# Laying out the first group of a residual attention kernel anew on one Trainium2 core

### What is the reference?

```python
q = split_heads(x @ Wq + bq)
k = split_heads(x @ Wk + bk)
v = split_heads(x @ Wv + bv)
scores = einsum('bhqd,bhkd->bhqk', q, k) / sqrt(64)
scores = scores + beta * adj
scores = where(adj > 0, scores, -9e15)
out = einsum('bhqk,bhkd->bhqd', softmax(scores), v)
out = layernorm(x + out)          # no gain, no bias, eps 1e-5
```

### What does the change do?

The places of the raw pieces are permuted: q and k pieces of pairs 0 to 2 lie in 0 to 5, Wv's in 6 to 11, and those of pairs 3 to 5 in 12 to 17. ScalarE rounds and GpSimd splits Wv's six pieces two at a time in stages 2, 3 and 4; before, four were done ahead of stage 0 and two in stage 1. TensorE's spread of the other pairs' maxima stands ahead of the first group instead of behind its first projection, the spread of pair 0's maxima and the fourth graph's transposes stand earlier. q and k pieces of pairs 3 to 5 are rounded and split a stage earlier, behind k's eviction. VectorE's pieces of work for the weights, the next x and its transposes stand in a function of their own, behind k's eviction and ahead of the turning of probabilities.

```diff
--- before.py
+++ after.py
@@ -321,14 +321,17 @@
 
         def slot(w, n):
 
-            return n if w == W_V else C + 2 * n + (w - 1)
+
+            if w == W_V:
+                return C + n
+            return 2 * n + (w - 1) + (C if n >= C // 2 else 0)
 
         def split_nth(w, n):
 
-            return slot(w, n) - C + 1
-
-
-        V_ORDER = [1, 2, 0, 3, 4, 5]
+            return 2 * n + (w - 1) + 1
+
+
+        V_ORDER = [4, 5, 0, 1, 2, 3]
 
         def x_all_ps(i):
 
@@ -436,7 +439,7 @@
 
                 if first:
 
-                    sp.wait_ge(w_split, 4)
+                    sp.wait_ge(wv_split, C)
                 else:
                     wait_alone(sp, y_stored, i.count(16, 0))
                 sp.dma_start(y[1 - i.parity], x_g[i.next().index()]).then_inc(y_loaded, 16)
@@ -452,8 +455,6 @@
                       .then_inc(p_written, 16)
                 wait_alone(sp, p_is_turned, stages(i, hp) - 1)
                 wait_alone(sp, p_written, i.count(PAIRS * 64, hp * 64 + 64))
-                if i is START and hp == 0:
-                    wait_alone(sp, wv_split, 4)
                 sp.dma_start(p_mixed.rearrange("p j h g b -> p (j h g b)"),
                              p_moved.rearrange("j r a n -> (j r) (a n)")).then_inc(p_loaded, 16)
 
@@ -552,11 +553,11 @@
                             add_to_y(*summed, half)
                     if k_ahead:
                         qk_rest(i, hp, 1)
+                    if 2 <= hp < PAIRS - 1 and first:
+                        for nth in range(2 * hp - 4, 2 * hp - 2):
+                            v_piece_rest(nth)
                     if 1 <= hp < 3 and first:
                         fill_y(i, range(2 * hp - 2, 2 * hp))
-                    if hp == 1 and first:
-                        for nth in range(4, C):
-                            v_piece_rest(nth)
                     if turned:
                         for half in range(2):
                             pT_rest(*turned, half)
@@ -582,8 +583,6 @@
             pool.tensor_copy(ident_b[:, :], ident[:, :]).then_inc(pool_set, 1)
             for c in range(C):
                 first_x_rest(c)
-            for nth in range(4):
-                v_piece_rest(nth)
             pool.wait_ge(small_loaded, 64)
             each_group(pool, group)
             for hp in range(PAIRS - 3, PAIRS):
@@ -714,8 +713,6 @@
                     for tile in V_TILES[hp]:
                         project_v(i, tile)
                 project(i, hp, 0, first)
-                if hp == 0 and first:
-                    spread_w(OTHERS_SCALED - 3, range(2))
                 if hp == PAIRS - 1 and first:
 
                     pe.wait_ge(wv_split, C)
@@ -745,13 +742,14 @@
             project_first_v(1, [0])
             spread_x(START)
             transpose_first_x(2)
+            transpose_first_x(3)
             project_first_v(1, [1])
-            transpose_first_x(3)
+            spread_w(PAIR_0_SCALED - 3, range(4))
             project_first_v(2, [0])
-            spread_w(PAIR_0_SCALED - 3, range(4))
             project_first_v(2, [1])
             project_first_v(3, [0])
             project_first_v(3, [1])
+            spread_w(OTHERS_SCALED - 3, range(2))
             each_group(pe, group)
             for half in range(2):
                 transpose_late(PAIRS - 2, half)
@@ -859,13 +857,7 @@
                 if not first:
                     for tile in V_TILES[hp]:
                         v_rounded(i, tile)
-                if 2 <= hp < PAIRS - 1 and first:
-                    round_piece(W_Q, hp + 1)
-                    round_piece(W_K, hp + 1)
-                if hp == 3 and first:
-
-                    act.wait_ge(w_split, 8)
-                if not last:
+                if not last and not first:
                     for c in X_CHUNKS[hp]:
                         x_chunk_rounded(i.next(), c)
                 if hp == 3 and not first:
@@ -878,6 +870,8 @@
                 qk_rounded(i, hp, 0)
                 if early:
                     qk_rounded(i, hp, 1)
+                    round_piece(W_Q, 3)
+                    round_piece(W_K, 3)
                 if scored:
                     for half in range(2):
                         exps(*scored, half)
@@ -886,9 +880,19 @@
                 if hp == 0 and first:
                     round_piece(W_Q, 2)
                     round_piece(W_K, 2)
-                if hp == 1 and first:
-                    for nth in range(4, C):
-                        round_v_piece(V_ORDER[nth])
+                if first:
+                    if hp == 3:
+
+                        act.wait_ge(w_split, 8)
+                        act.wait_ge(wv_split, 2)
+                    for c in X_CHUNKS[hp]:
+                        x_chunk_rounded(i.next(), c)
+                    if 2 <= hp < 4:
+                        round_piece(W_Q, hp + 2)
+                        round_piece(W_K, hp + 2)
+                    if 2 <= hp < PAIRS - 1:
+                        for nth in range(2 * hp - 4, 2 * hp - 2):
+                            round_v_piece(V_ORDER[nth])
                 if turned:
                     for half in range(2):
                         pT_hi_of(*turned, half)
@@ -907,22 +911,18 @@
             first_x_scaled(0)
             first_x_scaled(1)
             v_rounded(START, FIRST_V[3])
-            first_x_scaled(2)
-            first_x_scaled(3)
-            v_rounded(START, FIRST_V[4])
             round_piece(W_Q, 0)
             round_piece(W_K, 0)
+            first_x_scaled(2)
+            v_rounded(START, FIRST_V[4])
+            first_x_scaled(3)
             first_x_scaled(4)
+            v_rounded(START, FIRST_V[5])
             first_x_scaled(5)
-            v_rounded(START, FIRST_V[5])
             for n in range(6, 8):
                 v_rounded(START, FIRST_V[n])
-            for nth in range(2):
-                round_v_piece(V_ORDER[nth])
             round_piece(W_Q, 1)
             round_piece(W_K, 1)
-            for nth in range(2, 4):
-                round_v_piece(V_ORDER[nth])
             each_group(act, group)
             for half in range(2):
                 late_hi_of(PAIRS - 2, half)
@@ -1191,11 +1191,36 @@
                     done = dve.tensor_scalar(rows, rows, moments[:, g, 0:1], rstd[:, g:g + 1], ALU.subtract, ALU.mult)
                 return done
 
+            def first_group_more(hp):
+
+                after = START.next()
+                if hp == 1:
+                    split_piece(W_Q, 3)
+                    split_piece(W_K, 3)
+                    x_tops(after, [2, 3])
+                    x_power(after)
+                if hp == 2:
+                    dve.wait_ge(x_spread, 2)
+                    x_scale_of(after)
+                    for c in X_TURNS[hp]:
+                        turn_x(after, c)
+                if 2 <= hp < 4:
+                    split_piece(W_Q, hp + 2)
+                    split_piece(W_K, hp + 2)
+                if hp > 2:
+                    for c in X_TURNS[hp]:
+                        turn_x(after, c)
+                    for c in X_CHUNKS[hp]:
+                        x_chunk_rest(after, c)
+                if hp == 0:
+                    split_piece(W_Q, 2)
+                    split_piece(W_K, 2)
+
             def stage(i, hp, first, last):
                 scored, turned, summed = (stage_before(i, hp, n, first) for n in (1, 2, 3))
                 if hp == 0 and not first:
                     y_stats(i.before(), 0)
-                if hp == 1 and not first and not last:
+                if hp == 1 and not last and not first:
                     dve.wait_ge(x_loaded, i.count(64, 64))
                     x_tops(i.next(), range(2))
                 if not first:
@@ -1232,30 +1257,17 @@
                 qk_out(i, hp, 0)
                 if early:
                     qk_out(i, hp, 1)
-                    dve.wait_ge(wv_split, 2)
                 if scored:
                     mask_scores(*scored, 0)
                     mask_scores(*scored, 1)
-                if first and 2 <= hp < PAIRS - 1:
-                    split_piece(W_Q, hp + 1)
-                    split_piece(W_K, hp + 1)
-                if hp == 2 and first:
-                    dve.wait_ge(x_spread, 2)
-                    x_scale_of(i.next())
                 if summed:
                     attn_out(*summed, 0, i.next() if hp == 2 and not last else None)
                     attn_out(*summed, 1)
                 if k_ahead and not early:
                     qk_out(i, hp, 1)
-                if hp == 0 and first:
-                    split_piece(W_Q, 2)
-                    split_piece(W_K, 2)
-                if hp == 1 and first:
-                    x_tops(i.next(), [3])
-                    x_power(i.next())
+                if first:
+                    first_group_more(hp)
                 if turned:
-                    if first and hp == 2:
-                        dve.wait_ge(wv_split, C)
```

(18 more changed lines are left out.)

### Where does the old version spend its time?

The page is one execution under the profiler, slowest core; times in us unless marked ns, Lnnn a source line. Parts: engine busy times, 40 slices in busy tenths (PEclk is TensorE's granted clock), DMA queues, the critical chain, the costliest instruction groups (busy, mean ns, idle before and its releaser), DMA issues.

```text
span 2618.0 us, 63117 instructions
## 1 busy us (share of the span) xinstructions
PE 2577.0 (98%) x20763; PEld 1394.1 (53%) x20763; DVE 2062.9 (79%) x6451; ACT 1390.4 (53%) x3302; POOL 1390.0 (53%) x1304
## 2 busy tenths in 40 slices
PE   8899999999999999999999999999999999999997
PEld 4455555555555555555555555555555555555554
DVE  7887778877787877787877878777878777887866
ACT  4555555555455555455554555554555555555544
POOL 3555554555545555545555445555455555455553
PEclk9999999999999999999999999999999999999998
DMA  7445555445555445554455554455544555544542
GB/s 195 97 125 150 157 150 148 117 132 152 156 158 133 121 144 157 158 146 124 127 150 158 150 152 109 135 158 157 149 130 124 152 154 153 148 110 139 150 130 98
DMA packets 581735, 370.14 MB, mean 141 GB/s; under 512 B 400128, under 2 KB 523008, under 8 KB 581440
## 3 DMA queue, kind: packets, MB, share of 16 engines
q1 hardware_dynamic: 581264, 365.77, 50.4%
q0 software_dynamic: 176, 0.40, 0.1%
HBM read 216.14 MB, written 149.95 MB: 140 GB/s over the span
## 4 chain that ended last, share of the span: by engine, by line
PE 95%; DVE 3%; POOL 1%; ACT 1%; issue 0%; DMA 0%; SPq 0%; DVEq 0%; POOLq 0%; ACTq 0%
PE proj_ps L606 18%; PE proj_ps L607 18%; PE proj_ps L608 18%; PE proj_ps L639 9%; PE proj_ps L640 9%; PE proj_ps L641 9%; PE score_ps L654 6%; PE attn_ps L701 2%; PE attn_ps L703 2%; PE attn_ps L702 2%; PE proj_ps L622 1%; DVE w_lo L945 0%; DVE w_raw L1148 0%; DVE w_max L940 0%; POOL w_raw L541 0%
## 5 line engine op out<-in xcount | busy, mean ns | idle before, releaser
L527 POOL TENSOR_TENSOR q_lo<-qk,q_hi 128x512 f16<-128x512 f32 x192 | 222.2, 1157 | 693.9 <-ACT q_hi L789 693.8
L541 POOL TENSOR_TENSOR w_raw<-w_raw 128x512 f16<-128x512 f32 x380 | 432.9, 1161 | 201.5 <-ACT w_raw L840 201.5
L832 ACT ACTIVATE w_raw<-w_raw,lifted 128x128 f32<-128x128 f32 x1536 | 490.7, 390 | 12.4
L1148 DVE CUSTOM_DVE_ANT_0 w_raw<-score_ps,mask,s_back 128x128 f32<-128x128 f32 x1536 | 431.4, 345 | 39.2 <-PE score_ps L654 34.3
L789 ACT ACTIVATE q_hi<-qk 128x512 f16<-128x512 f32 x192 | 121.0, 630 | 632.7 <-DVE qk L1113 632.7
L606 PE MATMUL proj_ps<-xT_even,w_hi 128*128 128x512 f16 x1152 | 439.4, 381 | 4.8 <-DVE w_lo L945 4.8
L607 PE MATMUL proj_ps<-xT_even,w_hi 128*128 128x512 f16 x1152 | 439.1, 381 | 0.0
L608 PE MATMUL proj_ps<-xT_even,w_lo 128*128 128x512 f16 x1152 | 438.9, 381 | 0.0
L606 PE MATMUL proj_ps<-w_raw,w_hi 128*128 128x512 f16 x1152 | 436.7, 379 | 0.0
L608 PE MATMUL proj_ps<-w_raw,w_lo 128*128 128x512 f16 x1152 | 436.6, 379 | 0.0
L607 PE MATMUL proj_ps<-w_raw,w_hi 128*128 128x512 f16 x1152 | 436.5, 379 | 0.0
(11 more groups left out here) (132 smaller groups left out, 5274.4 us busy)
## 6 DMA issues: line engine op xcount, KB each, us to landing
p_moved<-w_raw SPq DMA_DIRECT2D x760, 128.0 KB, 2.3
w_raw<-p_moved SPq DMA_DIRECT2D x190, 512.0 KB, 3.3
x_in<-in_x_dram SPq DMA_DIRECT2D x128, 384.0 KB, 6.2
y_even<-in_x_dram SPq DMA_DIRECT2D x16, 1536.0 KB, 8.0
w_raw<-in_x_dram SPq DMA_DIRECT2D x16, 1536.0 KB, 7.1
out_dram<-y_even SPq DMA_DIRECT2D x16, 1536.0 KB, 8.5
out_dram<-w_raw SPq DMA_DIRECT2D x15, 1536.0 KB, 8.3
adj_in<-in_adj_dram SPq DMA_DIRECT2D x32, 256.0 KB, 3.7
```

The lines of the kernel that those rows point to most:

```text
L527: pool.tensor_tensor(lo[:, hp % 2, :], qk32[:, is_k, :], hi[:, hp % 2, :], ALU.subtract).then_inc(qk_ready, 1)
L541: pool.tensor_tensor(lo, p_turned[:, :, half, :, :], hi, ALU.subtract).then_inc(pT_split, 1)
L832: done = act.activation(probs_of(i, hp, half, g), probs_of(i, hp, half, g), ACT.Exp, bias=lifted[:, at:at + 1], scale=-1.0)
L1148: done = dve.tensor_tensor_reduce(probs_of(i, hp, half, g), score_ps[half][:, rows].rearrange("p (j b) -> p j b", b=BLOCK), mask[:, i.pari ...
```

### What were the times without the change?

| | |
|---|---|
| median of three runs | 2619.39 us |
| the profiled execution's own time | 2619.76 us |
| its span | 2618.0 us |
| granted TensorE clock, mean | 0.994 |
| TensorE busy | 2577.0 us, 98% |
| VectorE busy | 2062.9 us, 79% |
| ScalarE busy | 1390.4 us, 53% |
| GpSimd busy | 1390.0 us, 53% |

### Did it help?

Change in run time: +0.62%.

The changed kernel takes 2635.84 us (median of four runs, 2633.88 to 2636.49) against 2619.47 us of four runs of the kernel before: 16.4 us slower, ratio 1.0062 with a 95% interval of 1.0045 to 1.008. Its profiled execution has a span of 2634.4 us. TensorE's busy time went from 2577.0 to 2580.9 us, so 3.9 us of the 16.4 are matmuls that ran at a lower clock, and 12.5 us are waits.

A forecast was written before the change was run, and what follows sets the result against it. TensorE was taken to bound the kernel; -8 -3.5 +2.5 us at the start and about +12 in stages 3 to 5 made some 3 us slower than 2619.47, so 2622.5 us was predicted, range 2613 to 2630.

The forecast's parts named there:

- The early part: Up to the first scores: VectorE's waits filled, constants some 8 us sooner, first scores at 58 us instead of 66.
- The wait of 3.5 us for split weights: TensorE's one wait for a split weight between 44 and 135 us, 3.49 us, was to go.
- the sum: -8 -3.5 +2.5 us at the start and about +12 in stages 3 to 5: some 3 us slower.
- The waits for attention: First attention near 86 instead of 90 us, then about 5 us lost in the next stage and 4 after.
- about +12 in stages 3 to 5: First group's loss: Wv's rounding (4 x 0.83 us) and splits (3.3), weights' rounding (1.75), between k and turned probabilities.
- the worse part: In three stages ScalarE rounds two Wv pieces (4 x 0.83 us), GpSimd splits them (3.3 us), before the turned probabilities.
- The wait for the spread of x: Next group's maxima and power come after two more splits on VectorE: some 3 us of waiting instead of 0.7.
- The other side: Wv's pieces taken in gaps, attention waits unchanged, early 8 us kept: 2611 us; chance 0.2 for faster by over 0.2%.
- its own steps: First attention near 86 instead of 90 us, then about 5 us lost in the next stage, 4 after.

### Why was the prediction wrong?

**The main cause.** The kernel became 16.4 us slower because, in stages 1 to 5 of the first group, work for the weights and the next x (rounding and splits of weights, the next x's scale, transposes and chunks) was moved on VectorE and ScalarE to behind the eviction of k, the copy of k's projection out of TensorE's accumulators. With that order alone put back the kernel took 2620.9 us beside 2619.3 of the kernel before; with Wv's pieces alone put back it still took 2631.3 us. With both put back, so that only the work ahead of the first group and the places of the raw pieces stayed changed, it took 2613.3 us, 6.0 less than before. On top of that kernel the order costs 18.0 us and the late pieces of Wv 7.6 us (22.4 together).

**The mechanism.** In the first group a loop runs from k's eviction over the turning on VectorE, the rounding on ScalarE and the split on GpSimd to TensorE's attention, and behind the attention stands the next projection of k. What VectorE does ahead of k's eviction it does while TensorE projects; what it does behind it lengthens the loop, and it then idles until k comes. In stages 2, 3 and 4 the turning starts 5.5, 8.7 and 3.8 us after k's eviction in the changed kernel, and 0.7 us after it each time in the kernel before: 15.9 us more in all. From 60 to 135 us VectorE waited 2.9 us for projections in the kernel before and 13.7 in the changed one:

```profile
DVE qk L1113 <- PE proj_ps L608: 2.9, 2, 1.6
DVE qk L1113 <- PE proj_ps L607: 13.7, 4, 5.3
```

Putting the turning ahead of all moved work in stages 2 to 4 brought the waits for attention from 8.9 and 7.4 us to at most 0.7 and the time to 2623.0 us, with no work taken out. That kernel also had GpSimd's filling of y behind the first turned probabilities and TensorE's wait for Wv's last piece behind the last projection of k, so a part of its gain is theirs. 9.2 us of waiting then stood ahead of group 1, as VectorE and ScalarE were behind by then: the turning is not the only thing that the moved work holds up.

**The early part was forecast nearly rightly.** The prediction had the first scores at 58 us instead of 66; they start at 58.33, and the third scores 8.2 us sooner (it had 9). The wait of 3.5 us for split weights went, as said. With Wv's pieces back early beside the same early part, the first scores started at 60.3 to 60.5 us, so some 2 of these 7.7 us hang on the late pieces. The third scores come that near in part by luck: the spread of the next x waited longer than said (below), and a wait of 0.8 us ahead of the second scores went that the sum did not have. The kernel with only this part and the places of the raw pieces changed is 6.0 us faster.

**The waits for attention were seen, but sized too small, and laid on the wrong work.** The prediction said "about +12 in stages 3 to 5"; from the third scores to the last k projection the changed kernel loses 18.2 us (from -8.2 to +10.0). The first attention came at 88.09 us where 86 was said, and it named Wv's pieces as the worse part with the weights' rounding beside them. It did not count the transposes, splits and chunks that VectorE does ahead of the turning. With Wv's pieces taken out of these stages, TensorE still waited 6.3 and 6.0 us; the first of these turnings started 7.7 us after k's eviction. The late pieces of Wv cost 7.6 us alone, the order 18.0. The clock after each wait was missing too: a pair of projections takes 9.5 us behind these waits where it takes 7.9 at full clock. The kernel before has such stretches too (9.4 us behind its own first attention); over the whole kernel the matmuls took 3.9 us more.

**One wait was missed altogether.** The sum ended at the last attention of the first group. But the next x's last two chunks, which group 1's first v projection needs, were moved behind k in stage 5 as well: 4.2 us of waiting and a clock of 0.80 in the 15 us behind it, 6.3 us of the start of group 1 (from +10.0 to +16.3). With these two chunks alone back ahead of q the kernel took 2628.4 us, 10.1 us more than the kernel before run beside it, where the changed kernel takes 16.4 us more: 6.3 us less. The diff showed this move; the sum had no term for it.

**The wait for the spread of x was sized too small.** It was to be "some 3 us" and was 4.8, since the two splits ahead of the maxima took 4.76 us beside GpSimd's filling of y, where a pair takes 1.94 us when GpSimd is still.

**The other side.** The strongest way to faster asked that ScalarE and GpSimd take Wv's pieces in gaps; with these pieces moved behind the turned probabilities of their stage the kernel took 2628.3 us, still 9.0 us more than before.

**The sum.** Laid along the starts of the same work in both traces, the 13.3 us between 2622.5 and 2635.8 fall into 0.8 us at the third scores, 6.2 us until the last k projection and 6.3 us at group 1. This says where the error lies; the causes are those of the runs above. The sum also did not follow from its own steps: a first attention 4 us sooner and then 5 and 4 us lost end 5 us slower, not 3, so the steps would have given about 2624.4 us.

### What carries over to other kernels?

When work is moved within a stage, draw the loop of engines that feeds the bounding one and ask of each moved piece on which side of the waiting point it lands: ahead of the eviction that waits for the bounding engine it can fill that wait, behind it it lengthens the loop. Here this order alone cost 18.0 us over stages 1 to 5. Follow the sum past the stage to the first use of everything that was moved, the next group's first operand included. A change with several parts can hold a gain and a larger loss: undoing the parts one by one found 6 us here. Look too at what a freed engine does next: taking Wv's pieces off GpSimd set its filling of y beside VectorE's splits, which then took 4.05 us instead of 1.91.

### What did the runs show of the hardware?

A two-input VectorE operation can take longer beside GpSimd: two splits (128 x 768, both inputs in on-chip memory) took 4.76 us from 61.53 us, while GpSimd filled y from 61.17 to 65.46, against 1.94 us at 45.88, where GpSimd was idle. With Wv's splits put back early, such pairs took 3.51 us (at 65.61) and 4.05 us (at 82.62) beside the filling of y, while two reductions of 128 x 768 beside the first of these fillings, at 69.04, took 1.80 us, as with GpSimd idle. A pair that VectorE had begun before GpSimd's next split kept its 1.91 us (at 78.40 in the changed kernel, GpSimd's split from 79.54).

```profile
45.88 1.94 DVE L945 SCALAR_TENSOR_TENSOR w_lo<-w_raw,w_scale,w_hi 128x768 f16<-128x768 f32 x2
61.17 4.29 POOL L511 TENSOR_TENSOR y_even<-y_even,bv_all 128x768 f32<-128x768 f32 x2
```

The Trainium skill, page "GPSIMD Engine Reference", section "Specifications", says that GpSimd's interfaces to the on-chip memory are shared with VectorE, with contention for instructions with two such inputs; the trace agrees, with 1.8 to 2.5 times the 1.94 us for the three pairs beside the filling of y.

A wait of TensorE can cost more than its length: behind each of the changed kernel's waits of 4.2 to 8.9 us matmuls start 0.43 us apart for a while instead of 0.22 (512 columns; 0.32 instead of 0.16 with the 384 columns behind the wait ahead of group 1), the lower of the two clock levels (1.2 and 2.4 GHz). In the kernel before, the same followed the 2.3 us wait at 47.6 us and not the 2.5 us wait at 63.5. With the 4.2 us wait ahead of group 1 removed, the kernel lost 6.3 us less against the kernel before. The Trainium skill, page "TensorE: Matmul & The Clock Gate", Part 1, names the same two levels and has the clock depend on how busy TensorE has been; the trace agrees.
